# Moving the low half of the sorted rows to TensorE and ScalarE, and the gates to a load of their own

## What was changed

The low half is formed in PSUM: the transposes of a group open an accumulation, ScalarE rounds the sum to f16, TensorE adds minus the identity times the rounded half, and ScalarE copies the rest out. The gates are multiplied by their scale before they are put in the rows, and four loads bring them from the sorted table to `gate_of`; VectorE scales nothing in the groups. Odd batches from 7 on are rounded to whole turns by VectorE, the others by ScalarE as before. The memsets that come once move behind the copies of the first groups' indices.

```diff
+def own_whole(b):
+    return b >= RING and b % 2 == 1
...
+                if g == XR:
+                    metas = sorted_rows.rearrange("(u p) c -> p u c", p=P)
+                    for q in range(4):
+                        us = slice(q * UNITS // 4, (q + 1) * UNITS // 4)
+                        sp.dma_start(gate_of[:, us, :], metas[:, us, D + 1:]).then_inc(meta_in, 16)
...
-                    mm = M.transpose(ps[:, g % 2, u * P:(u + 1) * P], xs[g % XR][:, u, 0:D], ident[:])
+                    mm = M.matmul(ps[:, g % 2, u * P:(u + 1) * P], xs[g % XR][:, u, 0:D], ident[:], start=(u == 0),
+                                  stop=False, is_transpose=True, skip_group_check=True)
...
+            def leave_low(g):
+                pe.wait_ge(xh_done, g + 1)
+                M.matmul(ps[:, g % 2, :], minus[:], xh[:, g * QUAD * P:(g + 1) * QUAD * P], start=False, stop=True,
+                         skip_group_check=True).then_inc(xt_low, 1)
...
                     write_part(b + 1)
+                for g in groups_at(b):
+                    leave_low(g)
+                if b + 1 < B:
                     read_part(b + 1)
...
+            def low(g):
+                act.wait_ge(xt_low, g + 1)
+                S.copy(xl[:, g * QUAD * P:(g + 1) * QUAD * P], ps[:, g % 2, :]).then_inc(xl_done, 1)
+
+            S.activation(minus[:], ident[:], ACT.Copy, scale=-1.0).then_inc(minus_done, 1)
...
                     keep_result(b - 2)
+                for g in groups_at(b):
+                    low(g)
...
-            V.tensor_tensor(row[:, :, D + 1:D + 1 + E].rearrange("p t e -> p e t"), pr[:], over_e(den[:]), ALU.mult
-                            ).then_inc(row_gates, 1)
...
+            dve.wait_ge(scales_done, 1)
+            link(V.tensor_scalar(den0[:], den[:], scl[:, 4:5], None, ALU.mult))
+            V.tensor_tensor(row[:, :, D + 1:D + 1 + E].rearrange("p t e -> p e t"), pr[:], over_e(den0[:]), ALU.mult
+                            ).then_inc(row_gates, 1)
...
+            def own_round(b):
+                dve.wait_ge(t1, b + 1)
+                need(dve, phase_done, b - 1)
+                V.tensor_scalar(whole[b % 2], turns[b % 2], ROUND, None, ALU.subtract).then_inc(t2, 1)
...
-            def low(g):
-                dve.wait_ge(xh_done, g + 1)
-                part = slice(g * QUAD * P, (g + 1) * QUAD * P)
-                V.tensor_tensor(xl[:, part], ps[:, g % 2, :], xh[:, part], ALU.subtract).then_inc(xl_done, 1)
-
-            def keep_goes(g):
-                dve.wait_ge(xs_in[g % XR], 16 * (g // XR + 1))
-                V.tensor_scalar(gate_of[:, g * QUAD:(g + 1) * QUAD, :], xs[g % XR][:, :, D + 1:], scl[:, 4:5], None,
-                                ALU.mult)
-                V.tensor_copy(goes[:, g * QUAD:(g + 1) * QUAD], xs[g % XR][:, :, D].bitcast(I32)).then_inc(goes_done, 1)
...
+                    dve.wait_ge(xs_in[g % XR], 16 * (g // XR + 1))
+                    V.tensor_copy(goes[:, g * QUAD:(g + 1) * QUAD], xs[g % XR][:, :, D].bitcast(I32)).then_inc(goes_done, 1)
```

More of the change, by code:

```diff
@@ L52, in groups_at @@
     return [2 * (b - B // 2), 2 * (b - B // 2) + 1] if B // 2 <= b < B else []
+def own_whole(b):
+    return b >= RING and b % 2 == 1
+ACT_WHOLE = [b for b in range(B) if not own_whole(b)]
+OWN_WHOLE = [b for b in range(B) if own_whole(b)]
 def need(eng, sem, count):
@@ L94, in program @@
         ident = sb("ident", [P, P])
+        minus = sb("minus", [P, P], F16)
         before = sb("before", [P, P], BF16)
@@ L232, in program @@
         wG_in, spread_done, b_done, c_done = sem("wG_in"), sem("spread_done"), sem("b_done"), sem("c_done")
+        xt_low, minus_done = sem("xt_low"), sem("minus_done")
         whole_done, init_done = sem("whole_done"), sem("init_done")
@@ L244, in program @@
             "mixed_done"))
-        goes_done, zeroed, returned = sem("goes_done"), sem("zeroed"), sem("returned")
+        meta_in, goes_done, zeroed, returned = sem("meta_in"), sem("goes_done"), sem("zeroed"), sem("returned")
         def loaded(eng, of, *most):
@@ L480, in turn_group @@
                 for u in range(QUAD):
-                    mm = M.transpose(ps[:, g % 2, u * P:(u + 1) * P], xs[g % XR][:, u, 0:D], ident[:])
+                    mm = M.matmul(ps[:, g % 2, u * P:(u + 1) * P], xs[g % XR][:, u, 0:D], ident[:], start=(u == 0),
+                                  stop=False, is_transpose=True, skip_group_check=True)
                 mm.then_inc(xt_done, 1)
+            def leave_low(g):
+                pe.wait_ge(xh_done, g + 1)
+                M.matmul(ps[:, g % 2, :], minus[:], xh[:, g * QUAD * P:(g + 1) * QUAD * P], start=False, stop=True,
+                         skip_group_check=True).then_inc(xt_low, 1)
+            pe.wait_ge(minus_done, 1)
             write_part(0)
@@ L648, in _ @@
                     S.copy(pT[:].rearrange("p g n -> p (g n)"), ps[:, 5, :]).then_inc(pT_done, 1)
-                whole_turns(b - RING)
+                if not own_whole(b - RING):
+                    whole_turns(b - RING)
             S.preload_act_table(ACT.Sin)
@@ L942, in to_turns, with rounded @@
                 dve.wait_ge(sum_done, b + 1)
-                need(dve, whole_done, b - 1)
+                if b >= 2:
+                    rounded(b - 2)
                 V.tensor_scalar(turns[b % 2], steps_sum[b % 2], w_turn, ROUND, ALU.mult, ALU.add).then_inc(t1, 1)
+            def rounded(b):
+                if own_whole(b):
+                    dve.wait_ge(t2, OWN_WHOLE.index(b) + 1)
+                else:
+                    dve.wait_ge(whole_done, ACT_WHOLE.index(b) + 1)
+            def own_round(b):
+                dve.wait_ge(t1, b + 1)
+                need(dve, phase_done, b - 1)
+                V.tensor_scalar(whole[b % 2], turns[b % 2], ROUND, None, ALU.subtract).then_inc(t2, 1)
             def to_phase(b):
-                dve.wait_ge(whole_done, b + 1)
+                rounded(b)
                 V.scalar_tensor_tensor(out=phase[:, b, :], in0=steps_sum[b % 2], scalar=w_turn, in1=whole[b % 2],
@@ L953, in _ @@
             for b in range(B + 1):
+                if b > 0 and own_whole(b - 1):
+                    own_round(b - 1)
                 if b < B:
@@ L1017, in _ @@
                 for g in groups_at(b):
[L1018 to L1025, removed]
+                    dve.wait_ge(xs_in[g % XR], 16 * (g // XR + 1))
+                    V.tensor_copy(goes[:, g * QUAD:(g + 1) * QUAD], xs[g % XR][:, :, D].bitcast(I32)).then_inc(goes_done, 1)
+                if b == B // 2:
+                    dve.wait_ge(dispatched, 16 * T)
+                    V.memset(gate_of[:, UNITS, :], 0.0)
+                    V.memset(mixed[:, UNITS * P:], 0.0)
+                    V.memset(xh[:, UNITS * P:], 0.0)
+                    V.memset(xl[:, UNITS * P:], 0.0).then_inc(zeroed, 1)
+            dve.wait_ge(meta_in, 16 * 4)
             dve.wait_ge(init_done, N_GROUPS)
```

## The computation

```python
xn = layernorm(x)                                   # 16 x 512 tokens, 128 wide
# attention-like part: rotating memory
omega = omega_base * softplus((xn @ W_dt1 + b_dt1) @ W_dt2 + b_dt2)
phi = cumsum(omega, axis=1)
content = (xn @ W_B + b_B) * xn
real = cumsum(content * cos(phi), axis=1); imag = cumsum(content * sin(phi), axis=1)
y = ((xn @ W_C + b_C) * (real * cos(phi) + imag * sin(phi))) @ W_out + b_out + D * xn
# feed-forward part: 8 experts, the 2 best of each token, gates renormalised
probs = top2(softmax(xn @ Wg + bg))
ffn = sum_e probs[e] * (gelu(xn @ W1[e] + b1[e]) @ W2[e] + b2[e])
out = x + y + ffn
```

## The kernel as it stood

| | before |
|---|---|
| median of 3 runs | 539.27 us (538.77 to 540.35) |
| profiled execution | 538.71 us, span 537.0 us |
| TensorE matmul busy | 396.8 us (74%) |
| VectorE busy | 420.5 us (78%) |
| ScalarE busy | 352.6 us (66%) |
| Pool busy | 292.3 us (54%) |
| mean granted TensorE clock | 0.846 |

### One profiled run, no edit

How to read it: one execution, slowest core, us unless ns; L and a number is a source line. 1 busy time by engine, 2 the same in 40 slices (tenths; PEclk the granted TensorE clock), 3 DMA queues, 4 the chain that set the end, 5 groups by cost and what they waited for, 6 DMA issues and landing times.

```text
span 537.0 us, 11739 instructions
## 1 busy us (share of the span) xinstructions
PE 396.8 (74%) x3391; PEld 294.3 (55%) x3392; DVE 420.5 (78%) x819; ACT 352.6 (66%) x695; POOL 292.3 (54%) x239
## 2 busy tenths in 40 slices
PE   0696302682197948769769888999999999999980
PEld 0452100120044433445447676789999999999970
DVE  4947899779899968999954545578888888888870
ACT  1688942994533133333327676799999999999960
POOL 4610048878788844436330000006488888888874
PEclk9999755557569777887758989999999999999995
DMA  8990001111101092442412000002222222222222
GB/s 271 381 314 4 1 21 37 42 48 42 48 31 33 31 183 64 78 107 61 102 22 40 1 2 3 2 2 27 27 23 28 28 28 28 28 27 26 27 28 20
DMA packets 30395, 31.11 MB, mean 58 GB/s; under 512 B 4016, under 2 KB 21120, under 8 KB 30336
## 3 DMA queue, kind: packets, MB, share of 16 engines
q0 software_dynamic: 13568, 12.89, 16.1%
q1 hardware_dynamic: 15008, 17.14, 10.1%
q10 hardware_dynamic: 1760, 0.33, 0.3%
HBM read 13.21 MB, written 17.07 MB: 56 GB/s over the span
## 4 chain that ended last, share of the span: by engine, by line
POOL 35%; PE 24%; issue 17%; DVE 16%; DMA 5%; POOLq 1%; ACT 0%; DVEq 0%; ACTq 0%; SPq 0%
POOL out L373 18%; POOL sorted_rows L340 16%; PE ps L502 4%; PE ps L519 3%; PE ps L504 3%; PE ps L392 3%; PE ps L518 3%; PE ps L503 3%; DMA acc<-sorted_rows 3%; PE ps L520 2%; PE ps L387 2%; DVE row L1001 2%; DVE planes L732 1%; DVE acc L1005 1%; DVE planes L979 1%
## 5 line engine op out<-in xcount | busy, mean ns | idle before, releaser
L373 POOL DMA_INDIRECT out<-shared,goes x64 | 138.6, 2165 | 109.3 <-DVE shared L1047 86.0
L692 ACT ACTIVATE exln<-ps,b1T,scl 128x256 f32<-128x256 f32 (+1 forms) x364 | 164.5, 534 | 33.4 <-PE ps L504 24.9
L518 PE MATMUL ps<-w2h,acc 128*128 x620 | 113.9, 220 | 1.2 <-DVE shared L1047 0.9
L520 PE MATMUL ps<-w2h,acc 128*128 x620 | 114.0, 221 | 0.0
L519 PE MATMUL ps<-w2l,acc 128*128 x620 | 113.8, 220 | 0.1
L1038 DVE SCALAR_TENSOR_TENSOR acc<-exln,scl,acc 128x1024 f16<-128x1024 f32 (+1 forms) x91 | 102.5, 1126 | 10.1
L340 POOL DMA_INDIRECT sorted_rows<-row,pos x64 | 95.2, 1488 | 22.3 <-issue 19.2
L502 PE MATMUL ps<-row,w 128*128 128x256 f16 (+1 forms) x364 | 95.9, 264 | 13.7 <-issue 13.7
L504 PE MATMUL ps<-row,w 128*128 128x256 f16 (+1 forms) x364 | 95.9, 264 | 0.0
L503 PE MATMUL ps<-row,w 128*128 128x256 f16 (+1 forms) x364 | 95.4, 263 | 0.0
L1035 DVE TENSOR_SCALAR acc<-exln,scl 128x512 f16<-128x512 f32 (+1 forms) x91 | 40.7, 447 | 52.6 <-ACT exln L692 52.6
(11 more groups left out here) (200 smaller groups left out, 651.4 us busy)
## 6 DMA issues: line engine op xcount, KB each, us to landing
acc<-sorted_rows SPq DMA_DIRECT2D x16, 274.0 KB, 4.3
out<-acc POOLq DMA_DIRECT2D x16, 256.0 KB, 4.8
acc<-in_L_attn_x SPq DMA_DIRECT2D x2, 1280.0 KB, 8.5
out<-acc SPq DMA_DIRECT2D x2, 1280.0 KB, 12.5
shared<-in_L_ffn_W SPq DMA_DIRECT2D x1, 2048.0 KB, 15.6
acc<-in_L_attn_x SPq DMA_DIRECT2D x1, 1024.0 KB, 13.7
out<-acc SPq DMA_DIRECT2D x1, 1024.0 KB, 11.2
sorted_rows<-row,pos POOLq DMA_INDIRECT x64, 2.6
```

What stands on the lines that cost most here:

```text
L373: G.indirect_dma_start(out, bass.IndirectOffsetOnAxis(ap=goes[:, u:u + 1].bitcast(U32), axis=0), mixed[:, u * D:(u + 1) * D], None, bounds ...
L518: M.matmul(o, a, his[c], start=(c == 0), stop=False, skip_group_check=True)
L520: mm = M.matmul(o, b, his[c], start=False, stop=(c == CH - 1), skip_group_check=True)
L692: S.activation(gel[n % 2][:, c, 0:width], flat_ps[:, (2 + 2 * (n % 2)) * 512 + c * width:][:, 0:width], ACT.Gelu, bias=biases[c][:, bass.d ...
```

## Expected

Pool's dispatch was taken to set the end of ScalarE's stand, and VectorE the pace of eight recall batches. Dispatch +2.3, recall -8 and gates' loads +3 gave about -3 us: 536 us, range 528 to 553.

## Timing with the edit

The kernel now needs 1.6% less time.

The kernel after takes 530.9 us (median of four runs, 530.06 to 531.28) beside 539.02 us for the kernel before on the same chip: a ratio of 0.9842, 95% interval 0.9821 to 0.9863, or 8.1 us less. The profiled execution has a span of 528.8 us in place of 537.0.

What follows compares the result with a forecast made beforehand.

Steps and rivals of the forecast that it cites:

- the account of the dispatch: Pool's row-by-row dispatch: starts about 2.3 us later behind the scale chain and ends about that much later, +2.3 us.
- half of the time of the gates' loads would be waited for: Row queue, between fourth and fifth loads of rows: gates' loads take about 7.5 us, about half hides, +3 us once.
- the feed-forward stage would only shift: Feed-forward stage behind the recall: only shifts in time; no gain or loss counted.
- the -8 us: Eight recall batches with groups: about 1.5 us a batch leaves VectorE, 1 us of it counted, -8 us.
- counted as nothing: Rounding odd batches on VectorE: changes only a stage ending long before ScalarE's stand, so nothing counted.
- The rival that a packet of 32 bytes takes 58 ns: Row queue: gates hold it 30 us, fifth group some 22 us late, about 556 us; strongest way to slower (slower 0.30).

## Afterwards

### Why the prediction was right in its direction and too small

Forecast were 536 us (528 to 553) as 2.3 - 8 + 3 = about -3 us; measured were 530.9 us, -8.1 us. The direction, the range and the account of the dispatch held. Two steps failed: that half of the time of the gates' loads would be waited for, and that the feed-forward stage would only shift. The recall with these loads in it was forecast 5 us shorter and was 8.58 us shorter; the feed-forward was forecast unchanged and was 2.3 us shorter.

**The main cause: the low half left VectorE, which paced the recall.** In the kernel before VectorE was busy 45.4 us of the 46 from 206 to 252 us. Forecast was that two low halves and two gate scalings take 1.5 us off each of eight batches and that 1 us of it comes through, -8 us. The trace of the kernel after shows the recall 8.58 us shorter (72.82 us in place of 81.40) and its steady batches 8.03 us in place of 9.45; so 1.4 of the 1.5 us came through there, and the -8 us was itself some 1 to 2 us too small (8.58 us with the loads of gates in it, 10.3 with the low half alone). That it is the low half is shown from both sides: with the low half alone moved, the kernel took 527.84 us beside 539.96 us for the kernel before, and its recall 71.10 us; with the change complete but for the low half, 540.48 us, a ratio of 1.0009 where the whole change has 0.9842. TensorE's two extra matmuls (0.59 us together) and ScalarE's two copies (1.07 us) went into time in which both engines waited; TensorE still waited 1.78 us for the load of rows in the same batch. The forecast put low half and scaling into one sum; the scaling gives only 0.1 to 0.2 us a batch. With the low half on VectorE a steady batch takes 9.23 us without the scaling, beside 9.45 in the kernel before; with the low half gone, 8.03 us in the kernel after and about 8.2 in the kernel whose rows were early again, beside 8.26 with the scaling. The scaling's 1.15 us at the head of a batch was a wait for Pool, and with the scaling gone and the low half on VectorE it moved to the copy behind it. The Trainium skill's page "SBUF — State Buffer", under "Who interferes with whom", says that VectorE's copies and tensor_scalar forms can take a pair of ports that it shares with GpSimd, and that whoever comes second waits for the other's whole instruction. The trace agrees: the copy of 1.15 us ended at 250.12 us, Pool's products at 250.10.

**The dispatch: right.** The scaling of the gates ahead of the rows was to start the dispatch 2.3 us later and to shift what follows as much. The first row came 2.56 us later and the first product of recall batch 8 2.70 us later. With the rows early again and the gates scaled once after loading, that product came 2.75 us ahead of the kernel after's and the kernel took 527.03 us. One trace alone would not carry this, as that product moves by 2 us between kernels whose dispatch is the same, but all eight agree: 194.97 to 196.98 us where the dispatch starts early, 197.72 to 199.97 where it starts late. So scaling the gates ahead of the rows cost more than it gave: with the scaling behind the loads the change took 527.03 us, and the low half alone 527.84.

**The rounding: counted as nothing; not settled.** The step was that the phases end long before ScalarE's stand, so that sharing their rounding is idle. The dispatch runs beside the phases and the first recall batches, so VectorE's work may set its pace. With all rounding on ScalarE again the dispatch took 116.6 us in place of 114.6 and the kernel 533.0 us, a ratio of 0.9898 in place of 0.9842. But kernels without the shared rounding differ by 2 us among themselves, and in that execution TensorE's clock cost 1.5 us in the feed-forward as well. A gain of about 1 us by sharing is likely and not shown.

**The loads of gates: mis-sized, +3 us forecast, 0.4 us in the trace.** Their length was sized well: about 7.5 us forecast, 6.43 us measured. The step that failed was that half of it would be waited for. The batch with the fifth group's turn began late for other reasons (the batch ahead took 10.35 us, in part for the load in front of the gates), so the load behind the gates had landed when TensorE came to it: no wait for the fifth group, 0.36 us for the sixth. With these loads issued last of all, batches 8 to 10 were only 0.4 us shorter and the whole recall 1.1 us. The kernel then took 528.5 us, a ratio of 0.9811 in place of 0.9842; that is 1.7 us, with overlapping intervals, so the times alone exclude neither nothing nor the 3 us. The rival that a packet of 32 bytes takes 58 ns, and the time 556 us, fell with it: 6.43 us times 16 engines over 8,192 packets is 12.6 ns, an estimate that takes the packets as evenly spread. The place has no slack to spare, however: with the dispatch early again, the same loads held the fifth group's turn for 1.65 us.

**"The later feed-forward stage only shifts": wrong by 2.3 us.** It became shorter. From its first matmul to the hidden half of the third item it took 10.51 us before and 8.77 after; 1.5 us of that lie between the hidden half of the first item and that of the third, 7.18 us before and 5.70 after. In the kernel before TensorE stood 5.29 us ahead of the first item, with a granted clock of 0.50, the lower of its two levels (1.2 of 2.4 GHz), and had 0.52 in the first 10 us of the stage. After, the low halves are ready while TensorE still projects, and it goes on without a stand; the clock is 0.50 when the stage begins, rises 0.9 us into it and is 0.95 over the first 10 us. That the clock makes the 1.5 us was shown in the kernel before: twelve matmuls on unused data in the stand brought the 7.18 us to 5.82 and the time to 536.94 us beside 539.96. The Trainium skill's page "TensorE: Matmul & The Clock Gate", Part 1, says that the half rate is the default state and that activity releases it; the trace with the twelve matmuls agrees, 0.58 over the 7 us that end with them and 1.00 in the 10 us behind.

What let the clock rise in the kernel after is not shown, and these 1.5 us may be luck of the profiled execution. With the low half alone moved, and with the rounding put back on ScalarE, TensorE had no stand either, and yet had 0.63 and 0.52 in the first 10 us and took the 7.18 us again. In the first of these two it was at work from 261.62 us on and stayed at the lower level until 275.17, so that here activity alone does not tell when the clock rises.

The other 0.6 us came at the end, where Pool's last scatters stood 2.23 us in place of 3.23; why is open.

### What to carry to other kernels

Rank what an engine may give away by what its removal alone does to the period, not by its busy time: 8.2 us of gate scaling were mostly a wait that moved to the next instruction, while 10.8 us of low halves came back as time, 10.3 us of the recall when they alone were moved. A correction that subtracts what was rounded can be added in PSUM by minus the identity, and so moved to TensorE and ScalarE, if both stand idle in that stage. When a stage in front gets shorter, look at what TensorE does just ahead of the next one: a stand there was paid again in the clock of the next stage (7.18 us, and 5.82 with the stand filled), but work without a stand did not always bring the clock.

### What the runs showed of the hardware that was not expected

- Loads in packets of 32 bytes were quick: 8,192 of them landed in 6.43 us, 12.6 ns each if 16 engines shared them evenly, about as the queue of small constants had it (15 ns).
- A copy of 128x4 words on VectorE took 0.15 us alone and 1.15 us when it came up during Pool's product, at whose end it ended (250.12 and 250.10 us).
- TensorE's granted clock can stay at half through most of 10 us of dense matmuls after a stand (0.52 from 276.4 to 286.4 us of the kernel before), and without a stand as well (0.50 from 263.9 to 275.2 us with the low half alone moved, TensorE busy all the while).
